# DeepFM forward pass: a sixth column of table rows fetched one by one instead of gathered

## What was changed

The field 25 of tile 7 joins the columns that aren't gathered. Its 128 rows are issued one by one: 80 by SyncE, behind its four columns, 32 by ScalarE in tile 6 (12, 10 and 10, behind the groups 0, 1 and 4) and 16 by ScalarE in tile 7 (8 and 8, behind the groups 0 and 1). GpSimd issues one gather less, in tile 7, and tile 7 gets a `bring_home`, which its `turn_x` of group 5 waits for.

```diff
-ALONE = [(2, FIELDS - 1), (3, FIELDS - 1), (5, FIELDS - 1), (6, FIELDS - 2), (6, FIELDS - 1)]
+ALONE = [(2, FIELDS - 1), (3, FIELDS - 1), (5, FIELDS - 1), (6, FIELDS - 2), (6, FIELDS - 1), (7, FIELDS - 1)]
 EARLY_ALONE = 2
-BY_SP = len(ALONE) - 1
+BY_SP = 4
+BY_ACT = BY_SP
+SHARED = BY_SP + 1
...
 ACT_ROWS = {0: 12, 1: 10, 4: 10}
+SHARED_BY_SP = 2 * RUN + RUN // 2
...
+            for b in range(0, SHARED_BY_SP, BATCH_ROWS):
+                load_alone(sp, mybir.EngineType.SP, SHARED * P + b, SHARED * P + min(b + BATCH_ROWS, SHARED_BY_SP))
             sp.wait_ge(y_ready, TILES)
...
             def fetch(t, g):
 
-                n = (t - 2) * RUN + sum(ACT_ROWS[a] for a in ACT_ROWS if a < g)
-                if n < P:
-                    if n == 0:
-                        act.wait_ge(rows_alone_ready, 1)
-                    load_alone(act, mybir.EngineType.Activation, BY_SP * P + n, BY_SP * P + n + ACT_ROWS[g])
+                if t < TILES - 2:
+                    n = BY_ACT * P + (t - 2) * RUN + sum(ACT_ROWS[a] for a in ACT_ROWS if a < g)
+                    rows_here = ACT_ROWS[g]
+                elif t < TILES - 1:
+                    n = SHARED * P + P - RUN + sum(ACT_ROWS[a] for a in ACT_ROWS if a < g)
+                    rows_here = ACT_ROWS[g]
+                else:
+                    n = SHARED * P + SHARED_BY_SP + g * RUN // 4
+                    rows_here = RUN // 4 if g < 2 else 0
+                if n == BY_ACT * P:
+                    act.wait_ge(rows_alone_ready, 1)
+                if rows_here:
+                    load_alone(act, mybir.EngineType.Activation, n, n + rows_here)
```

## The computation

```python
lin = bias + x_num @ w_num + lin_cat[fid, x_cat].sum(axis=1)
vc  = v_cat[fid, x_cat]                                   # 1024 x 26 x 64
v   = concatenate([x_num[:, :, None] * v_num, vc], axis=1)
s   = v.sum(axis=1)
interactions = 0.5 * (s * s - (v * v).sum(axis=1)).sum(axis=1, keepdims=True)
h = relu(concatenate([x_num, vc.reshape(1024, -1)], axis=1) @ W1 + b1)   # 1677 -> 1024
h = relu(h @ W2 + b2)                                                    # 1024 -> 512
h = relu(h @ W3 + b3)                                                    # 512 -> 256
y = lin + interactions + h @ Wo + bo
```

## Baseline

| what | us |
|---|---|
| device time, median of 3 (range) | 278.67 (278.66 to 279.52) |
| device time of the profiled execution | 279.53 |
| its span | 277.7 |
| TensorE matmuls busy | 240.3 (87%) |
| GpSimd busy | 195.3 (70%) |
| VectorE busy | 126.9 (46%) |
| ScalarE busy | 73.7 (27%) |
| 203 gathers busy, and idle ahead of them that nothing else explains | 194.4, and 61.0 |

### One profiled run, no edit

One profiled execution on the slowest core, in us unless ns is written; L12 is line 12 of the kernel. 1 busy time (PEld: TensorE's weight loads), 2 busy tenths in 40 slices (PEclk: granted clock), 3 DMA queues, 4 the chain that ended last, 5 costly groups with the idle time before them and its releaser, 6 DMA issues. The chain is left out here.

```text
span 277.7 us, 4613 instructions
## 1 busy us (share of the span) xinstructions
PE 240.3 (87%) x1168; PEld 189.2 (68%) x1168; DVE 126.9 (46%) x329; ACT 73.7 (27%) x133; POOL 195.3 (70%) x211
## 2 busy tenths in 40 slices
PE   0168559999999879999799979999799999999896
PEld 0135437788787657888488867887488887877685
DVE  2878654756831713336150713336051634254544
ACT  2446433424120301214030401213130222113151
POOL 4777777777777777777777777777777777777400
PEclk9999997999999999999999999999999999999999
DMA  6799997354334432343334342443334332432200
GB/s 188 252 237 254 299 307 152 25 90 47 33 25 35 30 31 26 28 30 37 31 25 29 37 31 25 30 30 33 30 28 31 26 28 26 30 27 26 21 2 2
DMA packets 13026, 18.56 MB, mean 67 GB/s; under 512 B 5300, under 2 KB 6712, under 8 KB 13000
## 3 DMA queue, kind: packets, MB, share of 16 engines
q0 software_dynamic: 6496, 6.77, 29.3%
q10 hardware_dynamic: 3312, 7.90, 8.6%
q1 hardware_dynamic: 3192, 3.60, 4.8%
HBM read 18.25 MB, written 0.00 MB: 66 GB/s over the span
## 5 line engine op out<-in xcount | busy, mean ns | idle before, releaser
L324 POOL DMA_INDIRECT emb<-in_table,rows x203 | 194.4, 958 | 64.4 <-issue 61.0
L369 PE MATMUL acc<-w_hi,x_hi 128*128 128x512 f32 x208 | 88.7, 426 | 2.2 <-ACT x_hi L615 2.2
L369 PE MATMUL acc<-w_lo,x_hi 128*128 128x512 f32 x208 | 83.2, 400 | 0.0
L377 PE MATMUL acc<-w_hi,x_lo 128*128 128x512 f32 x208 | 67.6, 401 | 0.0
L802 DVE TENSOR_TENSOR x_lo<-xT,x_hi 128x256 fp32r<-128x256 f32 (+1 forms) x58 | 22.9, 396 | 95.5 <-ACT x_hi L615 95.2
L615 ACT ACTIVATE x_hi<-xT 128x256 fp32r<-128x256 f32 (+1 forms) x58 | 20.9, 361 | 150.4 <-PE xT L351 127.1
L351 PE MATMUL xT<-ident,emb 128*128 128x128 f32 x104 | 22.1, 285 | 32.1 <-DMA emb<-in_table,rows 32.1
L369 PEld LDWEIGHTS acc<-w_hi,x_hi 128*128 128x128 f32 x208 | 39.8, 191 | 13.4 <-ACT x_hi L615 5.7
L377 PEld LDWEIGHTS acc<-w_hi,x_lo 128*128 128x128 f32 x208 | 39.3, 190 | 10.0 <-DVE x_lo L802 0.7
L369 PEld LDWEIGHTS acc<-w_lo,x_hi 128*128 128x128 f32 x208 | 39.9, 192 | 6.1
L351 PEld LDWEIGHTS xT<-ident,emb 128*128 128x128 f32 x104 | 13.1, 142 | 43.1 <-DMA emb<-in_table,rows 27.2
(11 more groups left out here) (99 smaller groups left out, 189.8 us busy)
## 6 DMA issues: line engine op xcount, KB each, us to landing
raw<-in_W ACTq DMA_DIRECT2D x15, 512.0 KB, 5.5
emb_early<-in_table SPq DMA_DIRECT2D x256, 0.3 KB
raw<-in_table SPq DMA_DIRECT2D x256, 0.3 KB
emb<-in_table,rows POOLq DMA_INDIRECT x203, 3.3
raw<-in_table ACTq DMA_DIRECT2D x128, 0.3 KB
raw<-in_W SPq DMA_DIRECT2D x3, 512.0 KB, 5.6
emb<-in_w_num SPq DMA_DIRECT2D x1, 504.8 KB, 4.5
raw<-in_v_num SPq DMA_DIRECT2D x1, 416.0 KB, 3.3
```

Of the source, the lines that this page charges most:

```text
L324: pool.indirect_dma_start(emb[p][:, f * ROW:(f + 1) * ROW], None, table, bass.IndirectOffsetOnAxis(ap=rows[p][:, f:f + 1], axis=0),).then_ ...
L369: pe.matmul(acc[p][h][:, :], x_hi[slot(t, p, g)][:, n * P:(n + 1) * P], w[:, k, h * BANK:(h + 1) * BANK], start=False, stop=False)
L377: mm = pe.matmul(acc[p][h][:, :], x_lo[slot(t, p, g)][:, n * P:(n + 1) * P], w1_hi[:, k, h * BANK:(h + 1) * BANK], start=False, stop=ends ...
```

## Timing with the edit

New time over old: 1.0081, so slower.

The change made the kernel slower: 281.21 us (median of 19 executions, 279.90 to 283.37) against 279.04 (19 executions, 278.46 to 280.72), a ratio of 1.0081 with a 95% interval of 1.0065 to 1.0098. The profiled execution is one of the shorter: 279.96 us, span 278.1, against 279.53 and 277.7 before. That of the kernel before was one of its longer ones. So the two traces differ by 0.4 us only, the medians by 2.2.

A forecast was written before the change was run, and what follows sets the result against it. It took GpSimd's gathers and TensorE to run nearly level where the change acts. TensorE about 3.0 us late into tile 7, less 2.1 given back by waits, made net about +0.9 us: 279.5 us, range 278.7 to 280.4.

The forecast's parts named there:

- The stall: Tile 6, behind group 4: ScalarE's added fetch delays TensorE 2.5 us, VectorE's later low part another 0.4; about 3.0 together.
- The rows that SyncE fetches and those that ScalarE fetches in tile 7: SyncE's 80 rows issued by about 245, in time for about 256; tile 7's fetches fit gaps of 4 us and more.
- The gather: Tile 7: one gather less lets TensorE be ready 0.9 us earlier at the end, worth at most 0.9 us alone.
- The net after the waits: Tile 7: about 3.0 us late on entry, gather waits give back 2.1, net about +0.9 us.
- The strongest way to the other side: Tile 6: two microseconds ahead of the fetch not needed, stall some 0.5 us, swallowed; 277.8 us; faster given 0.09.

## Review

### Why the prediction was wrong

**The cause.** The kernel got slower because ScalarE, after bringing the columns of tile 6 home, reads ten row numbers (2.33 us) and issues ten DMAs (3.39 us) ahead of the rounding that TensorE waits for. TensorE stands still for 2.15 us there and 0.21 us more for VectorE one group later. With only these ten rows given to SyncE the same change took 278.32 us, 0.8 us less than the kernel before on the same chip, instead of 281.21, 2.2 us more than the kernel before; with only these ten rows added to a kernel that keeps all gathers and loads the sixth column's row numbers, the time rose from 279.24 to 281.71, by 2.5 us. Both directions agree, so this is shown.

**The stall: right.** The prediction put TensorE's start on the waiting group at about 232.4 in tile 6, a delay of 2.5 us, and another 0.4 for VectorE, told as about 3.0 together. The trace has 231.88, in an execution that ran 0.4 us ahead of the one before at the start of tile 6 (ScalarE's first high part at 207.26, 207.67 before), and a second wait at 234.32. From the first turn of tile 6 to the first of tile 7 TensorE took 31.75 us, 28.73 before: 3.0 us late. The rows that SyncE fetches and those that ScalarE fetches in tile 7 were said to cost nothing. With them in place and the ten rows gone the kernel is at 278.32, so they cost nothing that shows. The lines of these two turns, before and after:

```profile
206.98 0.38 PE L351 MATMUL xT<-ident,emb 128*128 128x128 f32 x2
...
235.71 0.38 PE L351 MATMUL xT<-ident,emb 128*128 128x128 f32 x2
```

```profile
206.57 0.38 PE L356 MATMUL xT<-ident,emb 128*128 128x128 f32 x2
...
238.32 0.38 PE L356 MATMUL xT<-ident,emb 128*128 128x128 f32 x2
```

**The gather: right.** It was priced at 0.9 us at most. Taken away alone it brought 1.0 us (277.98 against 279.0, five executions), which agrees within the noise. Behind the stall it no longer shows: the last gather is issued 1.55 us earlier than before, and no turn waits for it.

**The net after the waits: wrong, and this is the step that failed.** The sum was 3.0 us of lateness less 2.1 us that the waits for gathers in tile 7 would give back, net 0.9, for every execution; the median rose by 2.2. At full clock the net holds. From its first turn to its last, tile 7 took 27.30 us before and 25.16 in the change, which is the 2.1. From the last waiting turn of tile 5 to the last turn of tile 7, four traces of the change took 0.8 to 1.1 us more than the kernel before. What the sum put at nothing is a stretch at half clock behind the stall, where the waits that could take it up are already spent: in a fifth trace the same stretch took 2.2 us more. Executions of the highest mean clock lost 1.1 us (280.13 against 279.03), those of the lowest 3.0 (281.93 against 278.96), so the median isn't that of the traces at full clock. How much of the missing 1.3 us comes from such stretches stays open.

**Why the clock now matters.** Before, executions of low and of high mean clock took the same time (278.96 and 279.03); TensorE had waits for gathers up to the last turn, and a gather set the end. After, the low ones take 1.8 us longer. The clock doesn't fall more in the change (mean over its executions 0.986, before 0.988). Two things are shown by one trace each: a fall in tile 2 is taken up by the next wait for a gather (0.53 us where there were 1.64, equal spans), and a fall right behind the stall of tile 6 is not (1.2 us lost to the end). The excess goes with a stall in tile 6. In three kernels without one (the ten rows given to SyncE, one gather taken away with nothing fetched for it, and the row numbers loaded alone) the medians moved like the traces, within 0.4 us. In three with one (the change, the ten rows alone added to a kernel with all gathers, and the change with ScalarE's rows read at other starts, which stalled TensorE for 1.76 us at an earlier group of tile 6) they moved 1.1 to 1.6 us further than the traces at full clock behind it. The Trainium skill's page "TensorE: Matmul & The Clock Gate", section "HAM oscillation — how this bites in real kernels", tells of a kernel whose waits for data, 3 to 5 us each, were followed by products at the lower clock. The trace with products every 0.43 us instead of 0.23 behind its stall shows such a fall after a shorter wait, 2.20 us, but four other traces of the change had nearly the same stall and full clock after it.

**What stays open.** No trace was had of the change's executions above 281 us. That they add up from falls behind the stall is the likeliest reading, but it wasn't seen: two traced executions had a low mean clock, 0.982, and both had their falls in tile 2 and earlier (280.83 and 280.08 us). The base was also a little low: 278.67 us from three executions, 279.04 from nineteen.

**The strongest way to the other side** was that the two microseconds ahead of the fetch wouldn't be needed in tile 6. They were: the read of the ten row numbers took 2.33 us there, as in the tiles 2 to 5 (2.35 to 2.38 in the same trace).

### What to carry to other kernels

Idle time of an engine in one trace is no account to draw on in full: ask in how many executions it is there, what else draws on it (here, falls of the clock), and compare the traces of executions that differ in granted clock before a delay is set against it. A fetch issued by a compute engine belongs where that engine's next result isn't needed for longer than the fetch lasts; ten rows in the wrong gap turned a gain of 0.8 us into a loss of 2.2. A kernel that spends its last slack on a stall can lose two things at once, the slack and the cover against clock falls that it gave.

### What the runs showed of the hardware

How long ScalarE took to read row numbers into registers changed with where the read started in the row of 32 numbers. Starts at a multiple of four, counted from zero: 8 numbers at 16 in 0.73 us, 12 at 0 in 0.96, 10 at 12 in 1.17, 10 at 0 in 1.16. Other even starts: 6 at 26 in 1.51 us, 10 at 22 in 2.33 to 2.39, 12 at 10 in 2.77. So the ten numbers behind group 4, which start at 22, cost 1.2 us more than ten that start at 12; an estimate from these rows is that the stall of 2.15 us would have been about 1.0 us with a better start. That wasn't tried by itself. The reason for the difference isn't shown. The Trainium skill's page "DMA: Bandwidth & Descriptors", section "Latency and other measured facts", names a floor of about 600 ns for such a load; the shortest here, 0.73 us, is in keeping with it.
